# Layer 1's attention: its lead-in in the projection phase, the feed-forward among its steps, the output bias on GpSimd, the residual in the output's block

### What does this kernel compute?

```python
idx = jnp.clip(r[None, :] - r[:, None], -64, 64) + 64
logits = einsum('bhqd,bhkd->bhqk', q, k) + einsum('bhqd,qkd->bhqk', q, embK[idx])
w = softmax(logits)
out = einsum('bhqk,bhkd->bhqd', w, v) + einsum('bhqk,qkd->bhqd', w, embV[idx])
s = out.reshape(...) @ Wo.T + bo
# feed-forward of layer 1, on the same normed x
h = (x - mean(x)) * rsqrt(var(x) + 1e-5) * ln_gamma + ln_beta
z = silu(h @ w1 + fc1_bias) @ w2 + fc2_bias
g = silu(x + 0.5 * z)
x = x_before + s * g
```

### Which lines change?

Five things, all in layer 1. A new class `BandEarly` holds buffers and semaphores of the attention that the projection phase now uses; there, the first two heads' queries are loaded, their four bias products made, kept and stored, the first head's skewed bias and keys loaded, GpSimd's constants set, and the feed-forward's variance taken. The key halves come in another order and the embedding stack is stored by three transfers, not nine. The feed-forward's turns and expansions are spread over the attention's steps. The addition of `fc2_bias` goes from VectorE to GpSimd. The gated residual runs in the output projection's block.

```diff
+class BandEarly:
+    ...
+    def first_products(self, pe):
+        for n in range(2 * self.FIRST):
+            head, x = divmod(n, 2)
+            if x == 0:
+                pe.wait_ge(self.q_loaded[head], 16)
+            after(pe, self.side_freed, n)
+            self.bias_products(pe, head, x)
+    def variance_steps(self, dve, stats):
+        ... bn_stats, bn_aggr, and EPS added: as in ffn_norm before
 def attention_band_phase(...):
@@ sync
-            query(0)
-            query(1)
-            keys(0)
-            query(2)
-            store_bias(0)
-            keys(1)
-            skew_bias(0)
-            store_bias(1)
-            skew_bias(1)
+            skew_bias(1)
+            keys(1)
+            query(2)
@@ gpsimd
-            for k in [k for pair in zip(k_first, k_last) for k in pair]:
-                nc.gpsimd.memset(k[2 * QUAD:FULL, :], 1.0).then_inc(k_ones, 1)
-            ...
             spread_bias(0)
-            spread_bias(1)
             fill_bias(0, 0)
             fill_bias(0, 1)
+            pool.wait_ge(ffn_normed, NT)
+            nc.gpsimd.tensor_tensor(c.xn[:, :, :], c.xn[:, :, :], rows_bias(ffn["b2"], NT), ALU.add).then_inc(ffn_based, 1)
+            spread_bias(1)
@@ tensor
-            for x in range(4):
-                chore("bias", x // 2, x % 2)
-            for g in range(NC):
-                ffn_turn(g)
-            for g in range(NC):
-                for m in range(FK):
-                    ffn_expand(g, m)
-            pe.wait_ge(ffn_turn_kept, NC)
             for n in STEPS:
                 ...
-                if DOWN <= n < DOWN + 4 * NC:
-                    ffn_contract(*divmod(n - DOWN, 4))
+                for work in ffn_steps.get(n, ()):
+                    ffn_work(*work.split())
+        ffn_steps = {0: ["turn 0"], 1: ["turn 1", "up 0 0", "up 0 1"], 2: ["up 0 2", "up 0 3"], 3: ["up 1 0"], 4: ["up 1 1"],
+                     5: ["up 1 2", "down 0 0"], 6: ["up 1 3"], 7: ["down 0 1"], 8: ["down 0 2"], 9: ["down 0 3"],
+                     10: ["down 1 0", "down 1 1"], 11: ["down 1 2"], 12: ["down 1 3"]}
@@ vector
             def ffn_norm():
-                ... bn_stats, bn_aggr, EPS
                 nc.vector.reciprocal(rstd[:, :], rstd[:, :]).then_inc(ffn_var, 1)
                 ...
-                nc.vector.tensor_tensor(c.xn[:, :, :], c.xn[:, :, :], rows_bias(ffn["b2"], NT), ALU.add).then_inc(ffn_based, 1)
@@ scalar
-            act.wait_ge(ffn_var, 1)
-            nc.scalar.activation(rstd[:, :], rstd[:, :], ACT.Sqrt).then_inc(ffn_root, 1)
-            ... the four bias keeps, the turns' and the expansions' activations
-            nc.scalar.activation(table[:, :], c.ident[:, 0:1], ACT.Exp).then_inc(exp_table, 1)
             for n in STEPS:
+                if n == 7:
+                    nc.scalar.activation(table[:, :], c.ident[:, 0:1], ACT.Exp).then_inc(exp_table, 1)
                 ...
                 if (at := tile_at(n, 1)):
                     keep_window(*at)
                 ...
+                for work in ffn_steps.get(n, ()):
+                    ffn_keep(*work.split())
                 for half, offset in enumerate((5, UT + 3)):
-                    if (head := head_at(n, offset)) is not None:
+                    head = head_at(n, offset) if n != 5 else None
+                    if n == 7 and half == 0:
+                        head = 0
+                    if head is not None:
                         light_left(head, half)
 def project_out_phase(...):
+            at = [dve.value_load(places[0:1, share:share + 1], min_val=0, max_val=N - NQ) for share in range(SHARES)]
             for g in range(NC):
                 dve.wait_ge(mixed, g + 1)
                 ...
+                dve.wait_ge(stored, g + 1)
+                roll_steps(c, dve, g, gate, prod, rolled, at)
+            dve.wait_ge(rolled, SHARES)
 def layer1(...):
@@ projections, sync
-                split.store_steps(sp, drams)
+                split.store_steps(sp, drams, range(1))
+                sp.wait_ge(split.stored, 16 * NPART)
+                early.load_query(sp, 0)
+                split.store_steps(sp, drams, range(1, 2))
+                early.load_query(sp, 1)
+                split.store_steps(sp, drams, range(2, 3))
+                sp.wait_ge(early.side_freed, 2)
+                early.store_bias(sp, 0)
                 sp.wait_ge(split.stored, split.store_count())
+                sp.wait_ge(early.helpers_made, 2)
+                early.load_keys(sp, 0)
+                sp.wait_ge(early.bias_stored[0], 16)
+                early.load_first_skewed(sp, 0)
+                sp.wait_ge(early.side_freed, 4)
+                early.store_bias(sp, 1)
+                early.load_first_skewed(sp, 1)
```

More of the change, by code:

```diff
@@ L210, in part_steps, with store_steps @@
         self.nc.vector.tensor_tensor(low, side, middle, ALU.subtract).then_inc(self.low_made, 1)
-    def store_steps(self, sp, drams):
-        for n, (side, b, chunks) in enumerate(self.halves):
+    def store_steps(self, sp, drams, which):
+        for n in which:
+            side, b, chunks = self.halves[n]
             d = drams[side]
@@ L266, in window_of, with __init__, load_query, load_keys @@
     return S - (BAND - edge), S, 0
-def attention_band_phase(c, tag, q_dram, k_drams, vh, heads_out, rel, ffn):
+class BandEarly:
+    NQS, NKS, NB, NR = 5, 4, 3, 3
+    FULL = STACK + NPART
+    FIRST = 2
+    def __init__(self, c, ctx, tag, q_dram, k_drams, rel):
+        self.nc, self.c, self.rel, self.q_dram, self.k_drams = c.nc, c, rel, q_dram, k_drams
+        self.q = [c.sb(ctx, f"{tag}_q{j}", [self.FULL, S], BF16) for j in range(self.NQS)]
+        self.k_first, self.k_last = [[c.sb(ctx, f"{tag}_{s}{j}", [self.FULL, S], BF16) for j in range(self.NKS)]
+                                     for s in ("k_first", "k_last")]
+        self.v = [c.sb(ctx, f"{tag}_v{j}", [P, 2, UT, QUAD], F32) for j in range(2)]
+        self.bias_rows = [c.sb(ctx, f"{tag}_bias_rows{j}", [P, UT, P], F32) for j in range(self.NR)]
+        self.first_skewed = c.sb(ctx, f"{tag}_bias0", [P, UT, BAND], F32)
+        self.bias_loaded = [c.sem(ctx, f"{tag}_bias_loaded0_{h}") for h in range(2)]
+        self.below = c.sb(ctx, f"{tag}_below", [P, P], BF16)
+        self.ident = c.sb(ctx, f"{tag}_ident", [P, P], BF16)
+        self.none = c.sb(ctx, f"{tag}_none", [P, UT], F32)
+        self.mv = c.sb(ctx, f"{tag}_ffn_mv", [P, NT, 2], F32)
+        self.rstd = c.sb(ctx, f"{tag}_ffn_rstd", [P, NT], F32)
+        self.v_started = c.sem(ctx, f"{tag}_v_started")
+        self.helpers_made = c.sem(ctx, f"{tag}_helpers_made")
+        self.q_loaded = [c.sem(ctx, f"{tag}_q_loaded{j}") for j in range(self.NQS)]
+        self.k_loaded = [c.sem(ctx, f"{tag}_k_loaded{j}") for j in range(self.NKS)]
+        self.bias_stored = [c.sem(ctx, f"{tag}_bias_stored{j}") for j in range(2)]
+        self.side_made = c.sem(ctx, f"{tag}_side_made")
+        self.side_freed = c.sem(ctx, f"{tag}_side_freed")
+        self.ffn_stat = c.sem(ctx, f"{tag}_ffn_stat")
+        self.ffn_aggr = c.sem(ctx, f"{tag}_ffn_aggr")
+        self.ffn_var = c.sem(ctx, f"{tag}_ffn_var")
+        self.ffn_root = c.sem(ctx, f"{tag}_ffn_root")
+    def load_query(self, sp, head):
+        j = head % self.NQS
+        sp.dma_start(self.q[j][0:STACK, :], query_stack(self.q_dram, head)).then_inc(self.q_loaded[j], 16)
+    def load_keys(self, sp, head):
+        j = head % self.NKS
+        for k, dram in ((self.k_first, self.k_drams[0]), (self.k_last, self.k_drams[1])):
+            sp.dma_start(k[j][0:STACK, :], key_stack(dram, head * DH)).then_inc(self.k_loaded[j], 16)
+    def store_bias(self, sp, head):
+        sp.dma_start(self.rel["bias_rows"][head % 2], self.bias_rows[head % self.NR][:, :, :]).then_inc(self.bias_stored[head % 2], 16)
+    def load_first_skewed(self, sp, half):
+        us = slice(4 * half, 4 * half + 4)
+        sp.dma_start(self.first_skewed[:, us, :], self.rel["bias_skewed"][0][:, us, :]).then_inc(self.bias_loaded[half], 16)
+    def bias_products(self, pe, head, x):
+        side = self.c.psum[:, 7, :]
+        for y in range(4):
+            u = 4 * x + y
+            last = self.nc.tensor.matmul(side[:, y * P:(y + 1) * P], self.q[head % self.NQS][0:STACK, u * P:(u + 1) * P],
+                                         self.rel["embk"], start=True, stop=True)
+        last.then_inc(self.side_made, 1)
+    def keep_bias(self, act, head, x):
+        side = self.c.psum[:, 7, :].rearrange("p (u x) -> p u x", u=4)
+        self.nc.scalar.activation(self.bias_rows[head % self.NR][:, 4 * x:4 * x + 4, :], side, ACT.Copy).then_inc(self.side_freed, 1)
+    def first_products(self, pe):
[5 more added lines that the diff above has]
+            self.bias_products(pe, head, x)
+    def first_keeps(self, act):
+        for n in range(2 * self.FIRST):
+            act.wait_ge(self.side_made, n + 1)
+            self.keep_bias(act, *divmod(n, 2))
+    def helper_steps(self, pool):
```

(47 more changed lines are left out.)

190 lines of the change are left out of this document (71 added, 119 removed).

### Where does the old version spend its time?

The page is one execution under the profiler, slowest core; times in us unless marked ns, Lnnn a source line. Parts: engine busy times, 40 slices in busy tenths (PEclk is TensorE's granted clock), DMA queues, the critical chain, the costliest instruction groups (busy, mean ns, idle before and its releaser), DMA issues. The chain is left out here.

```text
span 868.5 us, 18292 instructions; the slowest of 8 cores (855.6 to 868.5 us)
## 1 busy us (share of the span) xinstructions
PE 752.4 (87%) x6665; PEld 436.4 (50%) x6665; DVE 611.2 (70%) x1064; ACT 567.5 (65%) x1129; POOL 288.5 (33%) x467
## 2 busy tenths in 40 slices
PE   4699999999996367799999999999659859999857
PEld 2463333333334235465555556555437647777645
DVE  3577887887815638788888888893157737888834
ACT  4648877777884352699889888988435534555411
POOL 1550000000000064345545545532001257777400
PEclk9899999999998676899999999999869969999969
DMA  2211453554200354667677667752000142222100
GB/s 62 96 52 39 141 118 116 165 168 125 69 15 1 110 148 122 176 177 217 174 189 215 190 175 219 192 138 52 1 24 10 37 100 57 60 59 54 29 1 6
DMA packets 118898, 88.96 MB, mean 102 GB/s; under 512 B 22481, under 2 KB 106425, under 8 KB 118809
## 3 DMA queue, kind: packets, MB, share of 16 engines
q1 hardware_dynamic: 114665, 86.50, 35.9%
q10 hardware_dynamic: 4144, 1.30, 0.7%
HBM read 56.18 MB, written 31.23 MB: 101 GB/s over the span
## 5 line engine op out<-in xcount | busy, mean ns | idle before, releaser
L1310 DVE TENSOR_REDUCE l_att_negmax<-psum 128x1 f32<-128x1024 f32 x128 | 156.7, 1225 | 46.3 <-PE psum L1218 46.2
L1366 ACT ACTIVATE l_att_probsT<-psum 128x512 f32<-128x512 f32 x256 | 148.7, 597 | 39.7 <-PE psum L1240 38.0
L758 DVE TENSOR_REDUCE l_att_negmax<-psum 128x1 f32<-128x1024 f32 x128 | 156.7, 1225 | 4.4
L821 ACT ACTIVATE l_att_probsT<-psum 128x512 f32<-128x512 f32 x156 | 94.3, 607 | 14.4 <-PE psum L618 13.9
L1240 PE MATMUL psum<-l_att_qb,l_att_kb 75*128 75x512 bf16 x256 | 97.5, 384 | 0.5 <-ACT l_att_probsT L1366 0.3
L756 DVE TENSOR_TENSOR psum<-psum,l_att_bias 128x256 f32<-128x256 f32 (+1 forms) x128 | 52.5, 410 | 43.6 <-PE psum L594 23.5
L1256 PE MATMUL psum<-l_att_probsT,l_att_v 128*32 128x256 f32 x1024 | 81.6, 391 | 0.3 <-issue 0.2
L1218 PE MATMUL psum<-l_att_ka,l_att_qa 72*128 72x512 bf16 x256 | 76.5, 380 | 0.6 <-ACT l_h L1043 0.6
L2564 ACT ACTIVATE l_probs<-psum,l_negmax 128x1024 f32<-128x1024 f32 x32 | 35.6, 1114 | 59.6 <-DVE l_negmax L2443 59.6
L833 ACT ACTIVATE l_att_windows<-psum,l_att_negmax 128x256 f32<-128x256 f32 (+1 forms) x128 | 60.2, 470 | 17.2 <-DVE l_att_negmax L758 17.1
L609 PE MATMUL psum<-ident,l_att_windows 128*128 128x128 f32 x256 | 58.5, 290 | 4.0 <-ACT l_att_probsT L821 2.2
(11 more groups left out here) (406 smaller groups left out, 1623.0 us busy)
## 6 DMA issues: line engine op xcount, KB each, us to landing
l_att_bias<-l_bias_scratch SPq DMA_DIRECT2D x32, 512.0 KB, 6.9
l_band_scratch<-l_att_windows SPq DMA_DIRECT2D x128, 80.0 KB, 3.7
l_bias_scratch<-l_att_bias_rows SPq DMA_DIRECT2D x16, 512.0 KB, 6.4
l_att_band<-l_band_scratch SPq DMA_DIRECT2D x16, 512.0 KB, 5.2
l_bias_scratch<-l_fill SPq DMA_DIRECT2D x8, 384.0 KB
l_band_scratch<-l_fill SPq DMA_DIRECT2D x8, 384.0 KB
l_att_qa<-l_q_dram SPq DMA_DIRECT2D x16, 144.0 KB
l_att_ka<-l_k_dram SPq DMA_DIRECT2D x16, 144.0 KB
```

What stands on the lines that cost most here:

```text
L758: nc.vector.tensor_reduce(negmax[head % 2][:, u:u + 1], flat, AX.X, ALU.max, negate=True).then_inc(maxed, 1)
L821: nc.scalar.activation(probsT[n % NP][:, half * CH:(half + 1) * CH], turned_bank[half], ACT.Exp).then_inc(probs_ready[half], 1)
L1310: nc.vector.tensor_reduce(negmax[j][:, u:u + 1], score_bank[s % 2].rearrange("p a n -> p (a n)"), AX.X, ALU.max, negate=True).then_inc(max ...
L1366: nc.scalar.activation(probsT[s % NP][:, h * CH:(h + 1) * CH], turned_bank[h], ACT.Exp).then_inc(probs_ready[h], 1)
```

### How long did it take before?

| | us |
|---|---|
| runs | 912.2, 861.28, 865.31 (median 865.31) |
| the profiled execution | 870.21 |
| its span, on the slowest core (of 855.6 to 868.5) | 868.5 |
| busy: PE / DVE / ACT / POOL | 752.4 / 611.2 / 567.5 / 288.5 |

### What happened to the run time?

The kernel now needs 0.93% less time.

The changed kernel takes 858.05 us (median of 18 runs, 855.07 to 914.15) against 865.53 us of the kernel before beside it. The ratio is 0.9907, with a 95% interval of 0.9885 to 0.9928: faster by 0.9%, about 7.5 us. The forecast was 855 us.

The account below looks back on a forecast made before the run. The prediction took the chain to VectorE's first skewed bias addition as bounding layer 1's lead-in. It summed 865.3 - 6 (lead-in) - 4 (end of the phase) to about 855 us, range 846 to 863 us.

Parts of the forecast that it names:

- The first bias addition near 315 us instead of 327.5: Layer 1's lead-in: early query load and bias products let VectorE start adding the bias near 315 us, 12.5 us less.
- the one chain that bounds the start: Layer 1's lead-in: attention waits for VectorE's first skewed bias addition, 20.0 us after the first bias product.
- Some 6.5 us given back in the first steps: Attention steps 0 to 6: feed-forward expansions (8.83 us of TensorE) and turns now stand among them, exposing some 6.5 us.
- two named parts: Steps 0 to 6: TensorE needing more than VectorE's 1.65 us a step, and the later exponential; together some 6.5 us.
- The other named part: First steps: the later exponential opens the second head's fill, exposing part of the 6.5 us; no size of its own.
- Net 6 us in the lead-in: Layer 1's lead-in: 12.5 us less at VectorE's start, some 6.5 us given back, net 6 us less.
- 4 us at the end: End of the phase: fused residual lets the last addition end near 629, not 633.1, about 4 us less.
- The sum: Whole kernel: 865.3 - 6 (lead-in) - 4 (end of the phase), about 855 us.

### Why was the prediction right, and where its terms were off?

**What the change was worth.** The kernel became 0.9% faster (865.53 to 858.05 us). Half of it is that the gated residual no longer waits for a block's end: with that alone the ratio to before was 0.9952, and that of the whole change 0.9907. The other half hangs on the spreading of the feed-forward over the attention's steps: with all of the change but that, the ratio was 0.9951. With the spreading the attention starts 12.1 us earlier, loses 8.3 us of it within its first head, and runs its later heads 3.1 us shorter in the profiled executions.

The intervals of these two ratios, 0.9885 to 0.9928 and 0.9921 to 0.9981, just overlap; in the traces the two kernels are 8.7 us apart from layer 1's norm to the next.

The lengths of heads and the times after the norm below are medians of the eight cores of one profiled execution of each kernel; single waits and start times are of core 0 of the kernel named, or of core 4 of the kernel before. The norm is that of layer 1, and the maxima are VectorE's, one a step and eight a head; the first of them marks the attention's start.

**The first bias addition near 315 us instead of 327.5.** Right in size, and in mechanism but for one thing. It came at 316.47 on the profiled core, and the first maximum 39.4 us after the norm instead of 51.5. The estimate took the first product at 299 (measured 299.50), the skewed load's issue at 306.5 (measured 305.94), and the fill right behind its load. What was missing: the forecast named the bias as the one chain that bounds the start, and the spreading of the feed-forward as a price. Before the change the feed-forward's expansions, which stand ahead of the first scores on TensorE, ended 45.8 us after the norm, and the bias was filled at 51.0, so this second chain had 5 us to spare. With all of the early bias work kept and only the feed-forward put back ahead of the steps, the bias was ready at 38.8 us, but the expansions ended at 51.0, the first maximum came 51.9 us after the norm, and the ratio was 0.9951, no better than with the fused residual alone. The early work itself had used up the spare time: it lets the projection phase end later, so that the feed-forward's own normalisation starts 34.5 us after the norm and not 30.8. In this kernel the spreading is therefore the condition for the early bias and not only its price. The spreading without the early bias was not run; by the rows of before the first step would still wait for the fill.

**Some 6.5 us given back in the first steps.** The step was right in kind and too small: the first head went from 14.4 to 22.7 us, 8.3 us. It had two named parts, with no size of their own, so which of them was too small can't be said. That TensorE would need more than VectorE was only one side. VectorE did wait 4.32 us for the third tile's scores behind two expansions (TensorE had itself waited 1.61 us ahead of them for ScalarE to keep the turned tokens). But with the eight expansions made cheap, as bf16 products of the same shape, the first head still took 22.9 us: TensorE then waited 3.15 us for the third head's queries, which are loaded behind the second head's bias and keys. With that load issued first alone the first head took 21.9 us, with both 20.1. The cheap products also left the first head at a lower granted clock (0.58 against 0.86), so that their 22.9 us may hide some of what the expansions cost.

The forecast took the expansions at the 8.83 us of before, 1.10 each on average. After the change the first pair took 3.78 us, 1.9 each, but the clock explains little of the 8.3 us. Before, in the stretch of the expansions, and after them in the first steps:

```profile
311.50:315.80 4.30, 4.29 (x15) 2.85 (x14) 1.38 (x2) 3.43 (x4) 3.38 (x17) 0.52 0.45 143
315.80:322.40 6.60, 6.57 (x15) 1.91 (x15) 0.00 (x0) 4.81 (x7) 1.48 (x1) 1.00 0.86 243
...
327.50:334.00 6.50, 3.03 (x8) 0.70 (x8) 6.30 (x8) 1.85 (x4) 1.13 (x1) 0.50 0.18 62
```

(The columns are the stretch, its length, the busy time and count of TensorE, weight loads, VectorE, ScalarE and GpSimd, the granted clock, the transfers' share and rate.) And in the changed kernel, in the stretch of its first expansions and in the next:

```profile
319.30:324.00 4.70, 4.67 (x8) 2.21 (x9) 0.38 (x2) 2.82 (x4) 4.37 (x4) 0.50 0.67 226
324.00:330.00 6.00, 5.76 (x20) 2.14 (x19) 4.68 (x6) 3.75 (x8) 0.00 (x0) 0.89 0.09 32
```

Before, the first expansion (from 313.70) still ran at 1.2 GHz (0.52 up to 315.80) and took 2.08 us; the others ran at 2.4 GHz (1.00), behind a stretch in which TensorE had been nearly all busy, and the first steps behind them at 1.2 (0.50). After, the first two ran at 1.2 GHz: TensorE had stood idle for 8.85 us until 313.26, and again for 1.61 us right before the first expansion; then the clock rose to 2.4 within the first head. By the medians of the eight cores the first pair took 3.1 us before and 3.8 after, all eight 9.0 and 9.9. Against that stands the first contraction, 1.91 us before and 1.05 after, since the first head as a whole ran at a higher clock (0.86 against 0.59). So what the first head loses is, by these rows, mostly that the expansions' 9.9 us of TensorE now stand in it at all, and the waits for ScalarE, the load and the fill; how the 8.3 us divide among these is not shown.

The other named part, the later exponential that opens the second head's fill, was right: VectorE waited 3.21 us for it, and with that fill put ahead of the mask the first head took 20.6 us, 2.0 less.

**Net 6 us in the lead-in.** Measured 3.8 us at the second head's first maximum (12.1 less 8.3), and some 3.2 us at the third's, as the second head took 0.6 us more. This is the term that was mis-sized, mostly by the 1.8 us by which the giving-back was too small.

**4 us at the end.** Right: 3.9 us in the changed kernel (56.5 to 52.6), 3.6 us with this part alone.

**Not foreseen: the middle.** From the third head's first maximum to the sixteenth's the changed kernel took 213.3 us instead of 216.3, though nothing there was edited but a semaphore. Part of it sits in one place: the third head took 17.4 us before and 16.2 after, 1.2 of the 3.1 us. Core 4 of the kernel before:

```profile
353.15 0.81 SPq L410 DMA_DIRECT2D l_att_q<-l_q_dram  x1
...
360.52 0.58 PE L673 MATMUL psum<-l_embk_stack,l_att_q 72*128 72x128 bf16 x4 [2.61 <-DMA l_att_q<-l_q_dram]
```

The fifth head's queries, issued at 353.15, were needed in the third head's first step some 4.8 us later (360.52 less the wait of 2.61) and came after some 7.4. The third head took 21.4 us on this core. In the three kernels whose feed-forward lies ahead of the steps, eight of 24 cores took over 20 us for the third head; in the six with it spread, none of 48 took over 17. On each of the eight, TensorE waited 2.12 to 3.48 us for this load, and on none of the 48 over 0.5 us. On the same core of the changed kernel the four window stores ahead of that load are issued 4.0 us behind a bias load, not 1.8, and take 1.74 us to issue, not 3.14; the query load is issued at 348.55, 6.3 us before its product at 354.85. That the spread removes this wait is shown by the counts, above all by the kernel with only the feed-forward put back (three of its eight cores against none of the changed kernel's); that it does so by the earlier issue is argued from one core. The smaller waits of the later heads vary from one execution to the next (213.3 to 217.3 us among kernels with the same code there), and how much of the other 1.9 us is the change's is open.

**The named part,** the output bias on GpSimd: I left it out of the sum. Put back on VectorE, it stands alone between the feed-forward's normalisation and the first bias addition, where it takes 1.22 us, and the first maximum comes 1.4 us later. The timed ratios, 0.9918 and 0.9907, don't separate the two.

**The sum.** By the profiled executions, from layer 1's norm to the next is 10.9 us less: some 3.2 at the third head's start, 3.1 in the middle and 3.9 at the end (10.2; medians of single stretches don't add up exactly). The timed gain, 7.5 us between medians, is smaller; the profiled execution of before (870.21 us) was 4.7 us longer than its median, that of after (859.6 us) 1.6. The forecast of 10 us less had a lead-in gain that was too large and no middle. That it came close is partly luck, since these two offset each other. The order of the key halves, the three stores of the embedding stack and the earlier GpSimd constants were not run by themselves.

### What carries over to other kernels?

When a chain that bounds a stretch is to be shortened, look for the second chain behind it, and ask how much later the cure itself makes that one. Here the feed-forward ended 5 us ahead of the bias, and the early bias work pushed it back by about those 5 us, so that the early bias alone gave nothing. Work that is spread over steps should be priced where it lands. An average over its old block misleads when that block's clock changes within it: here the same expansion took 1.9 to 2.1 us at 1.2 GHz and 1.0 to 1.1 at 2.4, before the change and after it. And when a block ends between two dependent additions of one engine, merging the blocks is worth the whole gap, 3.6 to 3.9 us here, and can be had alone.

### What did the runs show of the hardware?

**A GpSimd operation held up a VectorE operation until it had ended.** The norm of layer 1 uses eight equal operations, and so does the feed-forward's normalisation; by source line, with least, median and largest duration in ns, alone and beside GpSimd:

```profile
L144 DVE TENSOR_SCALAR xn<-x,l_norm_mv,l_norm_rstd x8: 339/340/345, 279.4 to 281.2; 128x128 f32<-128x128 f32 x8
```

```profile
L849 DVE TENSOR_SCALAR l_att_probsT<-xn,l_att_ffn_mv,l_att_ffn_rstd x8: 334/338/1983, 311.8 to 316.2; 128x128 f32<-128x128 f32 x8
```

```profile
312.30 1.90 POOL L594 TENSOR_TENSOR l_att_bias_rows<-l_att_below,l_att_first_bias 128x1024 f32<-128x1024 bf16 x1
```

Alone, all eight took 339 to 345 ns. In the changed kernel's feed-forward norm the median was 338, but one took 1983, from 312.29 to 314.28, while GpSimd's spread ran from 312.30 to 314.20; another took 1327, up to 316.04, beside the fill that ended at 315.96. The eight took 4.77 us instead of 2.14. The same norm took 4.54 us before the change, beside GpSimd's constants, so this cost did not come with the change, and it stands ahead of the first bias addition. This agrees with the Trainium skill, "SBUF — State Buffer", section "SBUF: two separate sides", which calls the port pair of the two engines an exclusive lock, held for a full instruction.

In the projection phase the constants now run beside VectorE's splits, and on core 0 two of three bf16 casts there took 1.13 and 1.59 us where each took 0.69 before.

**Issuing a transfer took longer behind many others.** The second half of the first skewed load kept SyncE's queue from 307.78 for 3.25 us on core 0 (1.97 to 2.90 on the other seven), against 0.44 for the first half, and 0.50 for the same half before the change. The phase ended with it: the attention's first operations came at 311.50. What holds the queue was not tested.
